# Transposed one-hots of a graph attention message phase made on TensorE instead of stored and loaded, with joined halves of the corner messages, joined splits of the scores and a two-matmul first sum

## What was changed

- Message phase: the turned one-hots are no longer stored by the score phase and loaded here. ScalarE casts the upright one-hots to bf16, TensorE transposes the eight tiles into PSUM, and ScalarE copies them to one SBUF buffer; `factor_p` has one buffer. VectorE combines the corners of a group in two halves of four tiles, each with a semaphore increment and an index list of its own, so that GpSimd may issue four gathers at a time. The adds into `shift` and the softmax are interleaved.
- Score phase: no store of the turned one-hots and no wait for it; the splits of maxima and exponentials in three bf16 parts are one set of operations on a pair; ScalarE copies the maxima and computes the exponentials into a second place.
- First sum: two matmuls for each tile (64 and 32 columns) instead of three of 32, into 7 banks instead of 4, with one add at the end.
- In several phases the block numbers are read from registers for a whole group ahead of the wait (`blocks_of`).

```diff
@@ -90,6 +90,14 @@
+    def step(self, ins):
+        ins.then_inc(self.sem, 1)
+        self.n += 1
+        return self.n
+    def until(self, n):
+        self.eng.wait_ge(self.sem, n)
     def again(self):
@@ -190,6 +198,10 @@
     return eng.snap(k.registers[eng.engine][t], min_val=0, max_val=NB - 1)
+def blocks_of(k, eng):
+    return [block_of(k, eng, t) for t in range(T)]
...
@@ -968,11 +983,11 @@
                             to = at_block(acc, block_of(k, pe, t))
-                            for n in range(3):
-                                m = nc.tensor.matmul(to, hot_d[b % 2][:, :, t], feat[:, t, n * D_IN:(n + 1) * D_IN],
-                                                     start=False, stop=False)
+                            nc.tensor.matmul(to, hot_d[b % 2][:, :, t], feat[:, t, 0:2 * D_IN], start=False, stop=False)
+                            m = nc.tensor.matmul(to[:, 0:D_IN], hot_d[b % 2][:, :, t], feat[:, t, 2 * D_IN:],
+                                                 start=False, stop=False)
                         m.then_inc(summed, 1)
-                close_sums(k, acc_p, 4).then_inc(summed, 1)
+                close_sums(k, acc_p, 7).then_inc(summed, 1)
@@ -1695,13 +1710,21 @@
+    def put_half(self, dve, of, part, b, n):
+        to, H = self.now[b][:, n * T // 2:(n + 1) * T // 2], T // 2
+        dve.sem_inc(self.seen, 1)
+        dve.tensor_copy(to, of[:, part * T + n * H:part * T + n * H + H]).then_inc(self.ready, 1)
     def first(self, dve):
         for g in range(self.ahead):
             self.put(dve, g, g)
-def gather(pool, to, table, indices, i, b, gathered):
+def gather(pool, to, table, indices, i, b, gathered, half=None):
     for t in range(T):
+        if half is not None and t % (T // 2) == 0:
+            half(t // (T // 2))
         gathered.pace(pool, i, b, t)
...
@@ -1935,22 +1960,26 @@
-    HALVES = 2
-    def halves(self, dve, c, at, weights, msg):
-        corner, C = self.corner, self.C
+    PART = T // 2
+    def some(self, g, part, at, dims):
+        span = Convolution.SPAN
+        return window(g[:], (part * self.PART * span + at) * self.C, dims)
+    def part(self, dve, c, at, weights, msg, part):
+        C, tile = self.C, (Convolution.SPAN * self.C, self.PART)
+        now = slice(part * self.PART, (part + 1) * self.PART)
         for n in range(4):
-            v = corner(at, n // 2, n % 2, 0, 2)
-            m = dve.tensor_tensor(v, v, last(weights[:, :, 2 * n:2 * n + 2], C), ALU.mult)
-        c.after(m)
-        for n in range(4):
-            to = corner(at, n // 2, n % 2, 0, 1)
-            m = dve.tensor_tensor(to, to, corner(at, n // 2, n % 2, 1, 1), ALU.add)
+            v = self.some(at, part, n // 2 * 15 + n % 2 * 3, [tile, (C, 2), (1, C)])
+            m = dve.tensor_tensor(v, v, last(weights[:, now, 2 * n:2 * n + 2], C), ALU.mult)
         c.after(m)
         for a in range(2):
-            m = dve.tensor_tensor(msg[:, a].unsqueeze(2), corner(at, a, 0, 0, 1), corner(at, a, 1, 0, 1), ALU.add)
-        return m
+            to = self.some(at, part, a * 15, [tile, (3 * C, 2), (1, C)])
+            m = dve.tensor_tensor(to, to, self.some(at, part, a * 15 + 1, [tile, (3 * C, 2), (1, C)]), ALU.add)
+        c.after(m)
+        return dve.tensor_tensor(msg[:, :, now], self.some(at, part, 0, [(15 * C, 2), tile, (1, C)]),
+                                 self.some(at, part, 3, [(15 * C, 2), tile, (1, C)]), ALU.add)
...
@@ -2161,24 +2191,26 @@
-                def maxima(g):
+                def maxima(g, b):
                     dve.wait_ge(spread, g + 1)
-                    top = a.tops[:, tiles(g), :]
-                    dve.tensor_reduce(top.rearrange("p t h -> p (t h)"),
+                    dve.wait_ge(kept, g)
+                    dve.sem_inc(seen, 1)
+                    dve.tensor_reduce(top_exp[b % 2][:, 0].rearrange("p t h -> p (t h)"),
                                       spread_p[:].rearrange("p a b l -> p (a b) l"), AX.X, ALU.max).then_inc(maxed, 1)
-                    dve.wait_ge(maxed, g + 1)
-                    splits.put(dve, c, top, three(top16)).then_inc(topped, 1)
+                def parts(g, b, maximum=True):
+                    if maximum:
+                        dve.wait_ge(maxed, g + 1)
+                        dve.sem_inc(seen, 1)
+                    dve.wait_ge(exped, g + 1)
+                    pair_splits.put(dve, c, top_exp[b % 2][:].rearrange("p n t h -> p (n t) h"),
+                                    lambda n: both16[:].rearrange("p a t s h -> p (a t) s h")[:, :, n, :]).then_inc(topped, 1)
                 def products(g, i, b):
                     dve.wait_ge(loaded[b % 4], i * 32 + (b // 4 + 1) * 16)
                     c.after(dve.tensor_tensor(prod[b % 4][:], prod[b % 4][:], got[b % 4][:], ALU.mult))
                     dve.tensor_reduce(a.most[:, tiles(g), :], per_head(prod[b % 4]), AX.X, ALU.max).then_inc(multiplied, 1)
-                def exponentials(g):
-                    dve.wait_ge(exped, g + 1)
-                    splits.put(dve, c, a.exps[:, tiles(g), :], three(exp16)).then_inc(exp_split, 1)
@@ -2189,14 +2221,14 @@
                         below_maxima(g, b)
-                        maxima(g)
+                        maxima(g, b)
+                        parts(g, b)
                         products(g, i, b)
-                        exponentials(g)
                 below_maxima(G, G)
-                maxima(G)
-                exponentials(G)
+                maxima(G, G)
+                parts(G, G)
                 below_maxima(G + 1, G + 1)
-                exponentials(G + 1)
+                parts(G + 1, G + 1, False)
                 dve.wait_ge(summed, G + 3)
...
@@ -2276,20 +2309,25 @@
-            def copies(act, b, g, count):
+            def copies(act, b, g):
                 act.wait_ge(turned, g + 1)
-                act.wait_ge(stored[b], count)
-                act.sem_inc(seen, 1)
                 nc.scalar.copy(turned16[b][:], turned_p[:]).then_inc(copied, 1)
                 nc.scalar.copy(turned_s[:], turned_p[:]).then_inc(copied, 1)
-            def exps_of(act, g):
+            def exps_of(act, g, b):
                 act.wait_ge(lessened, g + 1)
-                nc.scalar.activation(a.exps[:, tiles(g), :], z[:], ACT.Exp).then_inc(exped, 1)
+                nc.scalar.activation(a.exps[:, tiles(g), :], z[:], ACT.Exp)
+                nc.scalar.activation(top_exp[b % 2][:, 1], z[:], ACT.Exp).then_inc(exped, 1)
+            def keep_maxima(act, g, b):
+                act.wait_ge(maxed, g + 1)
+                act.sem_inc(seen, 1)
+                nc.scalar.copy(a.tops[:, tiles(g), :], top_exp[b % 2][:, 0]).then_inc(kept, 1)
             @block.scalar
             def _(act):
+                act.sem_inc(kept, 1)
                 for g in range(2):
@@ -2299,17 +2337,18 @@
                         nc.scalar.copy(e_t[:], e_p[:, 0:LO]).then_inc(e_copied, 1)
-                        exps_of(act, g)
-                        copies(act, (b + 2) % 4, g + 2, i * 32 + 32 if b >= 2 else i * 32)
+                        exps_of(act, g, b)
+                        copies(act, (b + 2) % 4, g + 2)
+                        keep_maxima(act, g, b)
                         act.wait_ge(multiplied, g + 1)
                         act.sem_inc(seen, 1)
                         act.dma_start(group(a.prods, g), prod[b][:]).then_inc(stored[b], 16)
-                        act.dma_start(group(a.turned, g), turned16[b][:]).then_inc(stored[b], 16)
-                exps_of(act, G)
-                exps_of(act, G + 1)
+                exps_of(act, G, G)
+                keep_maxima(act, G, G)
+                exps_of(act, G + 1, G + 1)
                 for b in range(4):
-                    act.wait_ge(stored[b], QUADS * 32)
+                    act.wait_ge(stored[b], QUADS * 16)
@@ -2386,19 +2425,21 @@
         prod = [sb(k, ph, "prod", [LO, T, D_HID]) for _ in range(4)]
-        turned16 = [sb(k, ph, "turned16", [LO, T, LO], BF16) for _ in range(2)]
+        turned16 = sb(k, ph, "turned16", [LO, T, LO], BF16)
         hot_d = [sb(k, ph, "hot_d", [LO, T, LO]) for _ in range(2)]
         msg_d = [sb(k, ph, "msg_d", [LO, T, D_IN]) for _ in range(2)]
         alpha = [sb(k, ph, "alpha", [LO, H]) for _ in range(2)]
         below = [sb(k, ph, "below", [LO, H]) for _ in range(2)]
         total = sb(k, ph, "total", [LO, H])
-        factor_p = [pb(k, ph, f"factor_p{b}", [LO, 512]) for b in range(2)]
+        hot16 = sb(k, ph, "hot16", [LO, T, LO], BF16)
+        factor_p = pb(k, ph, "factor_p", [LO, 512])
+        turned_p = pb(k, ph, "turned_p", [LO, T, LO], BF16)
         acc_p = pb(k, ph, "acc_p", [LO, 4, 512])
         acc = acc_p[:].rearrange("p a (h f) -> p (a h) f", f=D_IN)
         picked, weighed, exped, based_d, summed_d, hot_made, own, fetched, seen = ph.sems(
             "picked", "weighed", "exped", "based_d", "summed_d", "hot_made", "own", "fetched", "seen")
```

(143 more changed lines are left out.)

1 line of the change is left out of this document (added).

## What the kernel has to compute

```python
# GIN layer, first sum: agg = segment_sum(x[src], dst)
# attention layer (2 heads of 32 features)
e = leaky_relu(feat_src[src] + feat_dst[dst], 0.2)
e = sum(e * attn, axis=-1)
m = segment_max(e, dst)
ee = exp(e - m[dst])
alpha = ee / maximum(segment_sum(ee, dst)[dst], 1e-9)
msg = softmax(feat_src[src] * r_feat * alpha, axis=-1)
rst = (feat + segment_sum(msg, dst).sum(heads)) @ W1 + b1
# second convolution of the spline layer, computed in the same phase
gathered = z[col * 125 + idx]                      # 8 corners of 64 features
conv = segment_sum(einsum("es,eso->eo", basis, gathered), row)
```

## Where the time went without the edit

| what | value |
|---|---|
| median of three executions | 11987.23 us |
| profiled execution, its own time | 11980.12 us |
| its span | 11978.3 us |
| PE busy | 5876.2 us (49%), 33282 instructions |
| PE weight loads busy | 4683.0 us (39%) |
| DVE busy | 6426.1 us (54%), 16744 instructions |
| ACT busy | 3351.6 us (28%), 7350 instructions |
| POOL busy | 5673.1 us (47%), 5785 instructions |
| DMA | 1760.01 MB, mean 147 GB/s |

### One profiled run, no edit

The page is one execution under the profiler, slowest core; times in us unless marked ns, Lnnn a source line. Parts: engine busy times, 40 slices in busy tenths (PEclk is TensorE's granted clock), DMA queues, the critical chain, the costliest instruction groups (busy, mean ns, idle before and its releaser), DMA issues. The chain is left out here.

```text
span 11978.3 us, 138424 instructions
## 1 busy us (share of the span) xinstructions
PE 5876.2 (49%) x33282; PEld 4683.0 (39%) x33411; DVE 6426.1 (54%) x16744; ACT 3351.6 (28%) x7350; POOL 5673.1 (47%) x5785
## 2 busy tenths in 40 slices
PE   4222243344756656566666466666534434742222
PEld 2111133333634334355555466666323333322222
DVE  6444455554411111266666788888545555644555
ACT  0000022222133333111111477777412121321111
POOL 2566555554055445255555355555055555035555
PEclk8555565555566766566666555555655555865555
DMA  6332222221655555222223699999311111776666
GB/s 192 106 107 60 59 56 56 56 57 38 192 178 190 183 183 190 35 68 68 67 70 66 226 346 349 346 348 347 117 43 38 39 39 38 281 262 205 192 204 178
DMA packets 894561, 1760.01 MB, mean 147 GB/s; under 512 B 486978, under 2 KB 487287, under 8 KB 889896
## 3 DMA queue, kind: packets, MB, share of 16 engines
q0 software_dynamic: 317952, 1023.05, 27.1%
q1 hardware_dynamic: 537384, 598.27, 15.0%
q10 hardware_dynamic: 39168, 138.04, 2.9%
HBM read 1150.36 MB, written 611.50 MB: 147 GB/s over the span
## 5 line engine op out<-in xcount | busy, mean ns | idle before, releaser
L1706 POOL DMA_INDIRECT got<-corners,now x1664 | 1664.3, 1000 | 1896.2 <-DVE now L1696 701.9
L1706 POOL DMA_INDIRECT got<-node_rows,now x1664 | 1616.3, 971 | 1912.9 <-DVE now L1691 1362.9
L1706 POOL DMA_INDIRECT got<-patches,now x832 | 805.7, 968 | 975.3 <-DVE now L1696 733.3
L902 POOL DMA_INDIRECT d_rows<-row x832 | 831.8, 1000 | 670.1 <-issue 483.0
L1622 PE MATMUL made_p<-weights,turned 64*128 64x320 f32 x2450 | 768.3, 629 | 601.8 <-issue 304.3
L659 POOL DMA_INDIRECT s_rows<-row_now,pos_i x784 | 754.0, 962 | 519.4 <-issue 507.0
L2477 PE MATMUL sum_p<-msg_s,hot_s 128*128 128x64 f32 x3328 | 734.2, 422 | 509.0 <-DVE msg_s L1952 509.0
L2477 PEld LDWEIGHTS sum_p<-msg_s,hot_s 128*128 128x128 f32 x3328 | 717.7, 332 | 514.9 <-issue 514.9
L2033 PE MATMUL acc_p<-msg,hot_s 128*128 128x32 f32 x1664 | 376.2, 402 | 995.3 <-DVE msg L1960 686.3
L1749 DVE TENSOR_TENSOR a<-a,sum_p 128x64 f32 x832 | 184.0, 221 | 1259.3 <-remote 574.5
L1646 ACT COPY z<-made_p 128x384 f32<-128x384 f32 x1225 | 523.7, 490 | 991.0 <-DMA d_rows<-row 519.4
(11 more groups left out here) (424 smaller groups left out, 14591.6 us busy)
## 6 DMA issues: line engine op xcount, KB each, us to landing
corners<-z SPq DMA_DIRECT2D x245, 960.0 KB
corners<-z SPq DMA_DIRECT2D x98, 864.0 KB
d_rows<-empty ACTq DMA_DIRECT2D x32, 1586.0 KB
row<-d_rows SPq DMA_DIRECT2D x104, 488.0 KB
corners<-z SPq DMA_DIRECT2D x49, 672.0 KB
s_rows<-empty ACTq DMA_DIRECT2D x32, 962.0 KB
row<-s_rows SPq DMA_DIRECT2D x104, 296.0 KB
got<-node_rows,now POOLq DMA_INDIRECT x1664
```

Source lines behind the costliest of these rows:

```text
L902: pool.indirect_dma_start(out=d_rows, out_offset=bass.IndirectOffsetOnAxis(ap=to[:, t, DPOS:DPOS + 1], axis=0), in_=row[b][:, t, :], in_of ...
L1706: pool.indirect_dma_start(out=to[b][:, t, :], out_offset=None, in_=table, in_offset=bass.IndirectOffsetOnAxis(ap=indices.now[b][:, t:t + 1 ...
```

## Expected

The prediction took VectorE as the message phase's limit before, and a closed loop through ScalarE and TensorE as its limit after. 11987 + 530 - 120 = 12400 us, between 12180 and 12560.

## Timing with the edit

The edit cost 5.3% of the run time.

| what | before | after |
|---|---|---|
| median | 11985.53 us (8 executions) | 12619.29 us (8 executions, 12599.65 to 12649.77) |
| ratio after to before | | 1.0529, 95% interval 1.0517 to 1.0541 |
| span of the profiled execution | 11978.3 us | 12627.8 us |
| PE busy | 5876.2 us | 5989.5 us |
| DVE busy | 6426.1 us | 6324.6 us |

The kernel is 5.3% slower. 577 of the 649 us by which the spans differ lie in the message phase. The first sum's matmuls run from 2993.1 to 3204.6 us in the kernel before, and not from about 2920 to 3170. Here are the corner sums of the kernel before and after, each the line of one tile: count, shortest/median/longest ns of one, start of the first and of the last.

What follows compares the result with a forecast made beforehand.

Steps and rivals of the forecast that it cites:

- The loop and its place: Message phase: a closed loop through ScalarE and TensorE takes 21.7 to 22 us a group against 16.8, about +530 us.
- The rival: Message phase: loop not closed, as TensorE's clock rises or work overlaps; VectorE stays the limit, about 11850 us; faster 0.14.
- VectorE's part: Message phase: the half-wise corner work costs VectorE about what the interleaved softmax gives back.
- The score phase: Score phase: no ScalarE wait for a buffer's store, up to 7.8 us, and five fewer small VectorE operations gain 80 us.
- The first sum: First sum: dropping a third of its 2496 matmuls, 171 us busy, gains 35 us.
- The hoisted register reads: Register reads hoisted ahead: a gain of 5 us.
- the three gains: Score phase 80 us, first sum 35 us and hoisted register reads 5 us, together 120 us off.

## Review

### Why the direction was right and the time beyond the range

**Main cause.** The change makes the turned one-hots of a group out of ScalarE's copy, and that copy stands behind ScalarE's exponentials of the group before. So a loop closes through in-order programs: destination one-hots (ScalarE) 3.5 us, their cast 1.0, exponentials 5.0, copy 1.0, factor lookup (TensorE) 1.2, corner sums 7.1, destination sums 3.6, and again. In the trace one turn is 22.21 us, a little less than their sum of 22.4 as each starts just before the last one's end; before, the corner sums came at about (1715.7 - 7) / 103 = 16.6 us a group. Over 104 groups the corner sums grew from 1715.7 to 2293.0 us, which is 577 of the 634 us. With the turned one-hots stored and loaded again, and all else changed, the kernel took 12029.8 us beside 12023.0 us of the kernel before. With nothing but the copy put ahead of the exponentials the turn became 3.5 us shorter, and the kernel took 12318.66 us where the changed one would take 12659, on a chip with 12023.0 us for the kernel before. The loop stays closed there, at 18.71 us a turn, and that kernel stays 296 us above the kernel before.

**The loop and its place: right.** The prediction named this loop and put it at 21.7 to 22 us a group, from durations of the kernel before; its own terms, with 0.5 us for handovers, add up to 22.2 us. The long terms were exact: 7.08 for 7.06 us of corner sums, 4.98 for 4.97 us of exponentials, 3.57 for 3.62 us of destination sums. The lookup was put at 0.5 us and took 1.17 us, while the handovers cost nothing to speak of: two errors that cancel by luck. The phase was put at +530 us and gave +577; 22.2 us against the 16.6 us a group before, in place of 21.7 to 22 against 16.8, would have given 582.

**The engines' order.** TensorE doesn't run the ready corner sums while it waits for the factors, though they depend on nothing of them: in the trace it sits idle 4.78 us ahead of the lookup, and the corner sums start right behind it. Their last input, VectorE's second half, was done at 7221.05 us, and they start at 7227.76. The Trainium skill, "TensorE: Matmul & The Clock Gate", section "Step-by-step: what each phase is for", says that the matmuls stay in program order and that only the weight loads are pulled ahead; by that rule the trace agrees.

**The rival.** The way to a faster kernel was that the loop isn't closed, as TensorE's clock rises or the work overlaps. The granted clock was 0.50 in the message phase before and after, and the loop was closed. In the kernel before the clock was 0.50 too in the tent and spline phases, where TensorE paused most (busy 40% and 28%), so pauses there hadn't raised it.

**VectorE's part: borne out as a whole.** The half-wise corners were to cost VectorE what the interleaved softmax gives back. With both kept and the one-hots loaded, the corner sums took 1705.1 us beside 1715.7, in one execution; the two weren't tried apart.

**The score phase: wrong.** The step said that ScalarE's waits ahead of its copy, up to 7.8 us, were waits for the store of a buffer, and that the phase would gain 80 us with them and five VectorE operations gone. It lost 35 us. In the kernel before the waits of that copy came to 498.1 us, and after it, with no store to wait for, to 565.1 us (line and engine, waited for, total us, times, longest):

```profile
ACT turned L2283 <- remote: 498.1, 57, 25.9
```

```profile
ACT turned L2314 <- DMA blocks<-found_i: 565.1, 57, 27.1
```

With the old score phase less its store, so again with no store to wait for:

```profile
ACT turned L2311 <- remote: 435.5, 51, 24.7
```

In the kernel before the copy waited for two things, the store and TensorE's transposes, and the name beside it was no evidence for the store: the second line names a DMA of a long finished phase, and the third has the old name without the store. With the old score phase less its store the phase took 1584.0 us beside 1590.8 with it, so the removed store gives about 7 us, no more than equal code moves (15 us). With joined splits it took 1625.8 to 1646.3 us: joining them costs 42 to 62 us, though it takes 78 us off VectorE's busy time (6402.9 us in all with the old score phase, 6324.6 with the new).

Why joining costs stays open. The joined split now also waits for the exponentials, but the trace doesn't bear that out as the reason: in the timeline of the changed kernel the exponentials end at 5512.98 us, before the maxima they are joined with (5514.79), and the waits at the head of the joined splits are 27.3 us in all, none of them put down to ScalarE by the profile. What did grow, and went back with the splits apart, are TensorE's waits ahead of the small matmuls that spread the scores, with nothing that the profile shows to wait for. Before, in the changed kernel, and with the old score phase less its store:

```profile
PE spread_p L2272 <- issue: 82.1, 122, 1.9
```

```profile
PE spread_p L2305 <- issue: 194.4, 196, 2.0
```

```profile
PE spread_p L2302 <- issue: 84.8, 126, 2.0
```

Other waits of this kind shrank: TensorE's come to 351, 421 and 381 us in all, in 1550, 1580 and 1550 us of the phase. VectorE's wait ahead of its first operation on the looked-up destination rows went with them, 55.8, 147.7 and 54.1 us. What makes TensorE issue so slowly there, some 0.7 us a matmul, no run shows.

**The first sum: wrong.** 35 us were taken off because 832 of 2496 matmuls go. TensorE's busy time there did fall, from 171 to 130 us, but the phase went from 211.5 to 210.2 us. Its engines wait for the load of the rows, 120.2 us before and 115.9 us after in VectorE, 186.7 and 186.9 us in ScalarE, at 241 and 242 GB/s. The busy time of TensorE was read, not the wait that ends last. That the load sets the pace is read from these waits, and no run tried it.

**The hoisted register reads.** A gain of 5 us was claimed. With the reads put back the kernel took 12651.54 us, 1.0523 times the kernel before, where the changed kernel took 1.0529 times: no gain is seen.

**The sum.** Predicted was 530 - 80 - 35 - 5. Measured, first to last matmul, was 577 + 35 - 1, and 45 us spread over phases whose work didn't change (second sum 19, tent phase 16, spline phase 8, turning phase 2); these come to 656 us, where the spans differ by 649. Equal code moved by 36 us in the second sum from kernel to kernel, so no cause is shown for these. The loop alone gives 11987 + 530 = 12517 us; the three gains, none of which came, took the forecast to 12400 and its upper bound to 12560, 59 us short of the median. The term most mis-sized is the score phase, 115 us; next come the 47 us of the loop and the 34 us of the first sum.

### What to carry to other kernels

When a load is replaced by work of the engines, write down each engine's program order around the new hand-over and add up the way from an operation to its own next turn: here terms from the old profile add up to 22.2 us where 22.21 was measured, with two small errors that cancel. A result that other engines wait for belongs ahead of work that can run beside them; one copy moved gave back 340 us. Price a gain by the wait that ends last in its stage, and trust a releaser's name only if the semaphores of the code allow it: 42 us of busy time taken off TensorE in the first sum didn't shorten it, and with 78 us taken off VectorE the score phase became longer.

### What was unexpected of the hardware

- Eight small lookups took 0.38 us on TensorE when they followed other matmuls in the kernel with loaded one-hots, and 1.17 us when they began after an idle wait of 4.78 us, at the same granted clock of 0.50; their weight loads took 0.50 and 1.09 us. With the copy put first they took 1.12 us after an idle wait of 1.30 us. What makes the difference isn't shown.
- Matmuls of the score phase came at intervals of about 0.7 us for some 10 us at a time, with nothing that the profile shows to wait for. Timeline of the changed kernel:

```profile
5512.78 0.20 ACT L2321 ACTIVATE top_exp<-z 128x16 f32<-128x16 f32 x1
...
5515.86 1.06 PE L2239 MATMUL turned_p<-ident,hot_d 128*128 128x128 bf16 x8
...
5529.76 0.26 PE L2305 MATMUL spread_p<-e_t,chosen 48*128 48x128 bf16 x1 [1.16 <-issue]
...
5530.46 0.26 PE L2305 MATMUL spread_p<-e_t,chosen 48*128 48x128 bf16 x1 [0.44 <-issue]
5531.16 0.45 PEld L2305 LDWEIGHTS spread_p<-e_t,chosen 48*128 48x128 bf16 x5 [1.30 <-issue]
5531.17 1.01 ACT L2314 COPY turned<-turned_p 128x1024 bf16<-128x1024 bf16 x1 [18.19 <-DMA blocks<-found_i]
```

ScalarE, whose last operation is the first line, stood idle 18.19 us ahead of its copy. The transposes that the copy waits for, the second line, had ended 14.25 us before it started, and there is no store to wait for: what held it isn't shown.
